# One exponential per score chunk, row sums on VectorE, and half of the probability copies moved to VectorE

## What was changed

Before, chunks 1 to 3 had two exponentials: one for the unmasked columns, which also summed them through `accum_out`, and one for the last 128 columns, whose masked sum VectorE made; a further addition joined the two. Now one exponential covers all columns, VectorE sums the whole row after the mask, and the addition and the memset that served it are gone. The copy of the transposed chunk to `ptbuf` was always on ScalarE; for chunks 0 and 2 it is now on VectorE.

```diff
-                    z0m = dv(lambda e: e.memset(dsc[:, 36:37], 0.0), ...)
...
-                        if lc > 0:
-                            e1 = ac(lambda e, sb_=sb_, lc=lc, Eslot=Eslot:
-                                    e.activation(out=Eslot[:, 0:128 * lc],
-                                                 in_=pb[sb_].ap()[:, 0:128 * lc],
-                                                 func=AF.Exp, scale=1.0 / np.sqrt(DK),
-                                                 accum_out=dsc[:, 36 + lc:37 + lc]), ...)
-                        e2 = ac(lambda e, sb_=sb_, lc=lc, Eslot=Eslot:
-                                e.activation(out=Eslot[:, 128 * lc:128 * lc + 128],
-                                             in_=pb[sb_].ap()[:, 128 * lc:128 * lc + 128],
-                                             func=AF.Exp, scale=1.0 / np.sqrt(DK)), ...)
+                        ee = ac(lambda e, sb_=sb_, ncols=ncols, Eslot=Eslot:
+                                e.activation(out=Eslot[:, 0:ncols],
+                                             in_=pb[sb_].ap()[:, 0:ncols],
+                                             func=AF.Exp, scale=1.0 / np.sqrt(DK)), ...)
...
                         z2m = dv(... e.tensor_reduce(dsc[:, 40 + lc:41 + lc],
-                                                 Eslot[:, 128 * lc:128 * lc + 128],
+                                                 Eslot[:, 0:ncols],
                                                  axis=AX.X, op=ALU.add), waits=[mk], ...)
...
-                        pte = evac(2, "scalar",
-                                   lambda e, lc=lc: e.copy(
-                                       ptbuf[:, 0:lc + 1, :],
-                                       pbb[2][:, 0:128 * (lc + 1)]),
+                        pte_eng = "scalar" if lc % 2 else "vector"
+                        ... (e.copy on scalar, e.tensor_copy on vector, same operands)
+                        pte = evac(2, pte_eng, fpt,
                                    waits=[ptm] + buf_war.get("ptbuf", []), ...)
...
-                    zsum = dv(lambda e: e.tensor_tensor(
-                        out=dsc[:, 36:40], in0=dsc[:, 36:40],
-                        in1=dsc[:, 40:44], op=ALU.add), waits=[z2m, e1, z0m], ...)
-                    rzb = dv(lambda e: e.reciprocal(dsc[:, 40:44], dsc[:, 36:40]), waits=[zsum], ...)
+                    rzb = dv(lambda e: e.reciprocal(dsc[:, 36:40], dsc[:, 40:44]), waits=[z2m], ...)
```

More of the change, by code:

```diff
@@ L891, in passA_g @@
                     adbuf = adbuf_a if h % 2 == 0 else adbuf_b
[L892 to L895, removed]
+                    z2m = None
                     adm_l, pte_l = [], []
@@ L906, in passA_g @@
                                       tag=f"{tag}s{G}_{h}_{lc}")
-                        if lc > 0:
-                            e1 = ac(lambda e, sb_=sb_, lc=lc, Eslot=Eslot:
-                                    e.activation(out=Eslot[:, 0:128 * lc],
-                                                 in_=pb[sb_].ap()[:, 0:128 * lc],
[L911 to L915, removed]
-                        e2 = ac(lambda e, sb_=sb_, lc=lc, Eslot=Eslot:
-                                e.activation(out=Eslot[:, 128 * lc:128 * lc + 128],
-                                             in_=pb[sb_].ap()[:, 128 * lc:128 * lc + 128],
[L919 to L922, removed]
+                        ee = ac(lambda e, sb_=sb_, ncols=ncols, Eslot=Eslot:
+                                e.activation(out=Eslot[:, 0:ncols],
+                                             in_=pb[sb_].ap()[:, 0:ncols],
+                                             func=AF.Exp,
+                                             scale=1.0 / np.sqrt(DK)),
+                                waits=[gm], tag=f"{tag}e_{G}_{h}_{lc}")
+                        bank_war[sb_] = ee
                         mk = dv(lambda e, lc=lc, Eslot=Eslot: e.tensor_tensor(
@@ L926, in passA_g @@
                             in1=tril01[:], op=ALU.mult),
-                            waits=[e2, init_gp], tag=f"{tag}mk{G}_{h}_{lc}")
-                        z2m = dv(lambda e, lc=lc, Eslot=Eslot:
+                            waits=[ee, init_gp], tag=f"{tag}mk{G}_{h}_{lc}")
+                        z2m = dv(lambda e, lc=lc, ncols=ncols, Eslot=Eslot:
                                  e.tensor_reduce(dsc[:, 40 + lc:41 + lc],
-                                                 Eslot[:, 128 * lc:128 * lc + 128],
+                                                 Eslot[:, 0:ncols],
                                                  axis=AX.X, op=ALU.add),
@@ L936, in passA_g, with fpt @@
                         ptm = tr_group(2, trs, waits=[mk], tag=f"{tag}pt{G}_{h}_{lc}")
-                        pte = evac(2, "scalar",
-                                   lambda e, lc=lc: e.copy(
-                                       ptbuf[:, 0:lc + 1, :],
-                                       pbb[2][:, 0:128 * (lc + 1)]),
+                        pte_eng = "scalar" if lc % 2 else "vector"
+                        if pte_eng == "scalar":
+                            def fpt(e, lc=lc):
+                                return e.copy(ptbuf[:, 0:lc + 1, :],
+                                              pbb[2][:, 0:128 * (lc + 1)])
+                        else:
+                            def fpt(e, lc=lc):
+                                return e.tensor_copy(ptbuf[:, 0:lc + 1, :],
+                                                     pbb[2][:, 0:128 * (lc + 1)])
+                        pte = evac(2, pte_eng, fpt,
                                    waits=[ptm] + buf_war.get("ptbuf", []),
@@ L962, in passA_g @@
                         yield
-                    zsum = dv(lambda e: e.tensor_tensor(
-                        out=dsc[:, 36:40], in0=dsc[:, 36:40],
[L965 to L970, removed]
+                    rzb = dv(lambda e: e.reciprocal(dsc[:, 36:40],
+                                                    dsc[:, 40:44]),
+                             waits=[z2m], tag=f"{tag}rz_{G}_{h}")
                     sdb = dv(lambda e, omgcol=omgcol: e.tensor_scalar(
-                        out=dsc[:, 44:48], in0=dsc[:, 40:44],
+                        out=dsc[:, 44:48], in0=dsc[:, 36:40],
                         scalar1=omgcol, scalar2=None, op0=ALU.mult),
```

## The computation

```python
a_mem = num_q / den_q
scores = jnp.einsum('bhld,bhmd->bhlm', qs, ks_) * inv_sqrt_dk
scores = jnp.where(causal_mask, scores, jnp.finfo(scores.dtype).min)
a_dot = jnp.einsum('bhlm,bhme->bhle', jax.nn.softmax(scores, axis=-1), vs)
a = gate * a_mem + (1.0 - gate) * a_dot
```

## The kernel as it stood

| what | value |
|---|---|
| time, median of 2 runs | 9595.93 us (9515.34 and 9676.52) |
| the profiled execution | 9439.87 us |
| its span on the slowest core (core 3) | 9438.3 us |
| spans of the 8 cores | 9370.0 to 9438.3 us |
| TensorE matmul busy | 5065.5 us (54%) |
| ScalarE (ACT) busy | 2908.6 us (31%) |
| VectorE (DVE) busy | 2903.9 us (31%) |
| mean granted TensorE clock, core 3 | 0.730 |

### One profiled run, no edit

The page is one execution under the profiler, slowest core; times in us unless marked ns, Lnnn a source line. Parts: engine busy times, 40 slices in busy tenths (PEclk is TensorE's granted clock), DMA queues, the critical chain, the costliest instruction groups (busy, mean ns, idle before and its releaser), DMA issues.

```text
span 9438.3 us, 81322 instructions; the slowest of 8 cores (9370.0 to 9438.3 us)
## 1 busy us (share of the span) xinstructions
PE 5065.5 (54%) x26688; PEld 2458.7 (26%) x26688; DVE 2903.9 (31%) x6569; ACT 2908.6 (31%) x5666; POOL 8.6 (0%) x14
## 2 busy tenths in 40 slices
PE   3856444435585644443558564444355866444437
PEld 1323222212232322221223232222122323222213
DVE  2124133343112423334311241333431124233343
ACT  3222333331322233342132223333313222333331
POOL 0000000000000000000000000000000000000000
PEclk9988766667798876666779887566577988766658
DMA  2010100001101010010110101000011010100010
GB/s 72 18 36 1 54 1 1 29 26 47 61 18 36 1 54 1 1 31 26 45 60 18 36 1 54 1 1 25 29 43 64 18 36 1 54 1 1 25 29 36
DMA packets 69433, 256.91 MB, mean 27 GB/s; under 512 B 7584, under 2 KB 7584, under 8 KB 69024
## 3 DMA queue, kind: packets, MB, share of 16 engines
q1 hardware_dynamic: 50592, 184.60, 6.1%
q10 hardware_dynamic: 18432, 67.12, 2.3%
HBM read 218.14 MB, written 33.55 MB: 27 GB/s over the span
## 4 chain that ended last, share of the span: by engine, by line
PE 45%; DVE 16%; ACT 15%; DMA 13%; issue 10%; DVEq 1%; ACTq 0%; SPq 0%
PE pb L170 36%; PE pb L183 6%; DVE a L699 4%; ACT ptbuf L938 2%; ACT warena L305 2%; PE pb L949 2%; DMA x_tm<-x 2%; ACT ebuf L909 2%; DVE a L692 2%; DMA warena<-wkfT 1%; ACT xn_fm L460 1%; ACT xn_tm L1002 1%; DMA out<-x_tm 1%; ACT xn_tm L998 1%; DVE ebuf L923 1%
## 5 line engine op out<-in xcount | busy, mean ns | idle before, releaser
L170 PE MATMUL pb<-a,warena 128*128 128x512 bf16 x6144 | 1446.0, 397 | 375.3 <-DVE a L699 156.1
L170 PE MATMUL pb<-xn_fm,warena 128*128 128x512 bf16 x5120 | 1161.1, 390 | 80.5 <-ACT xn_fm L460 51.5
L170 PEld LDWEIGHTS pb<-a,warena 128*128 128x128 bf16 x6144 | 615.0, 102 | 1184.9 <-issue 572.4
L183 PE MATMUL pb<-identb,ebuf 128*128 128x128 bf16 x2304 | 284.5, 260 | 1101.5 <-DVE ebuf L923 1101.5
L351 ACT ACTIVATE junkb<-x_tm 128x1024 bf16<-128x1024 f32 x256 | 270.4, 1056 | 1935.7 <-DMA x_tm<-x 697.3
L183 PE MATMUL pb<-identb,xn_tm 128*128 128x128 bf16 x2304 | 237.1, 276 | 1123.0 <-ACT xn_tm L415 804.1
L170 PE MATMUL pb<-ebuf,warena 128*128 128x512 bf16 x2048 | 510.9, 414 | 423.6 <-DVE a L763 396.9
L170 PEld LDWEIGHTS pb<-xn_fm,warena 128*128 128x128 bf16 x5120 | 508.8, 100 | 720.0 <-issue 155.1
L170 PE MATMUL pb<-xn_tm,ptbuf 128*128 128x512 bf16 x2048 | 469.4, 383 | 69.9 <-DVE ptbuf L580 69.9
L183 PEld LDWEIGHTS pb<-identb,xn_tm 128*128 128x128 bf16 x2304 | 195.4, 125 | 1173.8 <-issue 1171.0
L183 PEld LDWEIGHTS pb<-identb,ebuf 128*128 128x128 bf16 x2304 | 164.1, 109 | 1280.4 <-issue 1275.9
(11 more groups left out here) (104 smaller groups left out, 5347.3 us busy)
## 6 DMA issues: line engine op xcount, KB each, us to landing
out<-x_tm SPq DMA_DIRECT2D x64, 512.0 KB, 2.7
warena<-wkfT ACTq DMA_DIRECT2D x48, 512.0 KB, 3.8
warena<-wrT SPq DMA_DIRECT2D x48, 512.0 KB, 4.1
warena<-wvfT SPq DMA_DIRECT2D x48, 512.0 KB, 3.8
x_tm<-x SPq DMA_DIRECT2D x48, 512.0 KB, 3.8
warena<-wqaT SPq DMA_DIRECT2D x24, 512.0 KB, 4.1
warena<-wkaT ACTq DMA_DIRECT2D x24, 512.0 KB, 3.8
warena<-wqb SPq DMA_DIRECT2D x24, 512.0 KB, 4.4
```

Source lines behind the costliest of these rows:

```text
L170: return e.matmul(out, lhsT, rhs, start=st, stop=sp)
L183: return e.transpose(out, in_, ident)
```

## On the chip

The kernel now needs 2.3% less time.

| what | before | after |
|---|---|---|
| time, median | 9573.3 us (10 runs) | 9371.94 us (11 runs) |
| ratio after / before | | 0.9773, 95% interval 0.9706 to 0.984 |
| the profiled execution | 9439.87 us | 9272.19 us |
| its span on the slowest core | 9438.3 us | 9270.5 us |
| 16 head loops of a core, mean of 8 cores | 2810.1 us | 2649.7 us |

The change made the kernel faster, by 1.6 to 2.9%; whether by more than 2% is not settled. The ratio leaves out executions in which a die was granted a lower clock, so it is not the quotient of the medians. The last three lines are worked out from the records of the traces: a head loop goes from the first exponential after a segment's projections to the end of the last head's addition to the residual; an interleaved head is the time between the ends of two such additions.

The account below looks back on a forecast made before the run. The ordered chain of one query chunk, not a full engine, was taken to bound the stage. Savings of 112 x (0.70 + 0.16) + 16 x 1.05 = 113 us, perhaps 130, led to 9450 us, range 9310 to 9560.

Parts of the forecast that it names:

- 113 to 130 us: Whole kernel: 112 x (0.70 + 0.16) + 16 x 1.05 = 113 us saved, perhaps 130 with the deleted memset and gaps.
- a case that the forecast gave a chance of 0.2: Whole kernel: faster by over 2%, chance 0.2; within 2% had 0.75, slower by over 2% had 0.05.
- a chain bounds this stage, not an engine: Head passes: no engine is full; score matmul, exponentials, mask, transposes, copy and value matmul of one query chunk run in order.
- The forecast's way to the other side: VectorE becomes what every step waits for: wider sums and copies add 128 x 1.3 = 166 us, about 9650 us.
- 0.35 us for a chunk: Exponential step of the fourth chunk: 0.95 us becomes about 0.60, saving 0.35; the same taken for chunks 2 and 3.
- the second chunk of an interleaved head gains nothing: Its mask starts where VectorE's 0.68 us memory-pass sum ends, so the exponential is not what it waits for; saving nothing.
- 0.86: Saving per interleaved head in us: 0.70 from the exponentials plus 0.16 from the deleted addition, counted for 112 heads.
- The deleted addition: Before a head's scaled eviction, which waits for VectorE's last small step: removing the addition counts in full, 0.16 us.
- perhaps 130: Whole kernel: the 113 us saved may become 130 with the deleted memset and the gaps.
- The copies were put at nothing too: The two copies per head moved from ScalarE to VectorE: no effect on the time.
- The passes that run alone: The 16 of 128 head passes not interleaved with a memory pass: 1.05 us saved in each.

## Looking back

### Why the prediction was right, and which terms were too small

The forecast was 9450 us, with a range of 9310 to 9560, most likely within 2% of before, from 113 to 130 us saved; measured were 9371.94 us and a ratio of 0.9773 (0.9706 to 0.984). The middle of that interval lies beyond 2%, a case that the forecast gave a chance of 0.2; the interval does not exclude the other.

That the median fell into the range is in part luck. The forecast had no firm base: the same 113 to 130 us taken from the profiled execution of before (9439.87 us) give 9310 to 9327, and taken from the median of its two runs (9595.93) 9466 to 9483. The 11 times of the changed kernel spread from 9227.04 to 9623.39 us: five lie under the range, four in it, two above, and the median is the lowest of the four. The mechanism is judged by the head loops instead, which differ by less than 10 us between the cores of an execution.

Below, a head loop is the part of a segment in which its 8 heads are worked off; an interleaved head is one of the 112 (of 128) whose softmax pass is executed in turns with the memory pass of the head before. Times of both are worked out from the records of the traces.

**The main cause.** The kernel became faster because the exponential step of a score chunk, which lies on a chain that no other work covers, became 0.35 us shorter, and an addition of small sums left the end of that chain. With these and the copies left on ScalarE, the head loops of a core took 2662.8 us against 2810.1 before, 147 of the 160 us that the whole change took from them; with the copies moved alone they took 2801.4. The loops of the changed kernel take 2649.7 us.

**Right: a chain bounds this stage, not an engine.** VectorE's busy time rose from 2903.9 to 3048.6 us and the kernel was still faster. Nor was it ScalarE: with half of the copies taken off it and nothing else changed, its busy time fell from 2908.6 to 2822.0 us, and the loops by 9. The forecast's way to the other side, that VectorE becomes what every step waits for, did not come: with the sums cut back to 128 columns (the other columns' sums left out) an interleaved head took 18.65 us, against 18.64 with the wide ones. The wide sum runs beside the transposes.

**Right: 0.35 us for a chunk.** One activation of 512 columns took 0.60 us; from the first exponential's start to the mask it was 1.05 us before and 0.70 after in the fourth chunk, and 0.95 and 0.59 in the third. What the saving consists of was in the forecast only in part, which spoke of a second exponential and the accumulator's read and not of a wait: putting back two exponentials with the wait of the second on the first gives 0.97 us in the fourth chunk, without that wait 0.76 us. So 0.21 of the 0.35 us was ScalarE waiting for its own first instruction, 0.08 the read and 0.06 the second instruction. The Trainium skill, page "ScalarE: Activation LUTs", section "What ACT_TABLE_LOAD costs", states that back-to-back activations overlap by about 93 ns and that one with immediate scale and bias takes 186 ns plus 0.833 ns per column. The runs agree to 0.02 us: an overlap of 0.10 us, and 0.28 us for 128 columns and 0.60 for 512, where an estimate by the page's figures is 0.29 and 0.61.

**Near in size, wrong in its reason: the second chunk of an interleaved head gains nothing.** The forecast read that its mask waits for VectorE's 0.68 us sum of the memory pass and not for the exponential. Before, it did wait for the exponential: it began 0.10 us after the second exponential's end, and the sum would have let it go about 0.11 us sooner (it began 0.70 us after the sum's start, and 0.59 after the change). With the single exponential and the copies left on ScalarE, this mask came 0.12 us sooner (median of the heads of the first three segments, from the records), and only then the sum held it and kept the rest of the 0.35 us back. With that sum moved to a place where VectorE is idle, the head fell from 18.64 to 18.40 us.

**Too small: the sum, 113 to 130 us where the loops gave 160.** In the first three segments an interleaved head gained 1.13 us, not 0.86. The deleted addition was put at its busy time, 0.16 us; it counted with the gap to the step after it, 0.27 us from the last mask to the eviction, which is 0.11 more (about 12 us in 112 heads; the forecast's "perhaps 130" allowed for gaps). The second chunk, put at nothing, brought the 0.12 told above. The copies were put at nothing too: the one of the third chunk starts the value matmul 0.10 us sooner on VectorE and the one of the first chunk 0.08 us later, and in all they bring 9 us alone and 13 us on top of the rest. In the fourth segment, whose heads also convert weights on ScalarE, an interleaved head of 24.77 us became 23.38, which is 1.39; why it is more there was not tried. The passes that run alone gained about 1.3 us instead of 1.05 (from a segment's first exponential to its first head's end 34.38 us became 31.93, less the 1.13 of the interleaved part). With the copies left on ScalarE they gained 1.03 (32.25 us, less 1.10), so what is above the forecast there is the copies'.

**Not foreseen: 40 us on the slowest core that are not in the loops.** At a granted clock of about 0.73, the cores took 9403 us on average before and 9218 after (20 and 15 records of four cores), 186 us less, and the slowest of the four 9426 and 9226, 200 us less, where the loops account for 160. Single executions vary by nearly as much outside the loops: in the one profiled after, four cores took 6611 us there and the other four 6580. Before, the odd-numbered cores took 9422 us and the even ones 9385; after, 9220 and 9215. The gap between neighbours closed also in the kernel with the single exponential alone (9240 and 9240), and not in that with the copies alone (9413 and 9366). In the trace of before, nearly all of it lies in the four long stretches ahead of a sequence's first head loop, where the odd cores were 5 to 11 us slower on average. What made it is open. The time counts the slowest core, so this helped.

### What to carry to other kernels

On a chain that no other work covers, count starts to starts: an instruction of 0.16 us was worth 0.27 with its hand-over, and a wait of ScalarE on its own instruction just before cost more (0.21 us) than the second instruction (0.06) or the accumulator's read (0.08). Before you shorten a step, look what its consumer will wait for once the step is shorter: VectorE's sum, which had not held one chunk's mask before the change, kept about two thirds of that chunk's saving back after it (0.24 of 0.35 us), until it was moved. Lengthening work on another engine was free here where that engine would wait anyway, as the sums of up to 0.69 us did beside 0.59 us of transposes.

### What the runs showed that was not expected

The kernel lost part of the gain again behind the loop. Stretches of the kernel before (core 3), from the end of a segment's last head on (us; then busy us and instructions of PE, PEld, DVE, ACT and POOL; granted TensorE clock; DMA share; GB/s):

```profile
1289.70:1299.70 10.00, 1.18 (x12) 1.21 (x13) 8.36 (x12) 6.86 (x10) 0.00 (x0) 0.50 0.00 1
1299.70:1309.70 10.00, 8.41 (x52) 4.48 (x50) 1.32 (x2) 4.05 (x5) 0.00 (x0) 0.90 0.00 0
1309.70:1319.70 10.00, 10.00 (x48) 4.55 (x47) 0.00 (x0) 3.76 (x7) 0.00 (x0) 1.00 0.00 0
```

The same stretches of the kernel after (core 2):

```profile
1311.00:1321.00 10.00, 1.13 (x12) 1.16 (x13) 8.32 (x13) 6.86 (x10) 0.00 (x0) 0.50 0.00 1
1321.00:1331.00 10.00, 8.03 (x41) 4.27 (x41) 1.37 (x2) 2.91 (x4) 0.00 (x0) 0.60 0.00 0
1331.00:1341.00 10.00, 9.95 (x47) 4.58 (x47) 0.00 (x0) 3.92 (x6) 0.00 (x0) 1.00 0.00 1
```

TensorE leaves the loop at the lower of its two levels (0.50, 1.2 GHz), is nearly idle for 10 us, and then starts the projections. In the second stretch it was granted 0.90 of 2.4 GHz before and 0.60 after, and got 9 weight loads fewer done (50 and 41; the matmul records of the core shown for after are incomplete, 26253 of 26688). Over the 12 gaps between segments of a core the mean granted clock was 0.884 before and 0.858 after, and the gaps took 722 and 737 us: 15 us came back as cost. With the copies alone moved they took 714 to 715 us on the four cores at 0.73, with the single exponential alone 735 to 741 on all eight. By the records, the granted clock in such a second stretch was over 0.8 in 67 of the 96 gaps of the 8 cores before and in 9 after, in 89 with the copies alone moved and in 7 with the single exponential alone. With the memory pass's sum moved, whose loops are the shortest, it was in 60, and the gaps took 727 to 730 us on the four cores at 0.735. So the clock that a stage gets when it begins can change when the stage before it is changed, but here it did not go by how much that stage was shortened; what decided it was not tried.
